# One exponential over four heads in place of two over two heads, in the two global attentions

## The diff under test

Scores of all four heads are written in a row, and one count of `s_done` releases one exponential over four heads. Scores of the next step wait for that one exponential. The two events that stood after each pair now both stand after the scores. The masking works on four heads at once.

```diff
-        e_done = [sem(f"{tag}e_done{i}") for i in range(2)]
+        e_done = sem(tag + "e_done")
...
-                for pr in range(2):
-                    wait_apart(pool, e_done[pr], i * NS + t + 1, fence)
-                    for kb, off, at in parts:
-                        if page == 1:
-                            tile = p[:, t % PSLOTS, 2 * pr:2 * pr + 2, at:at + P]
-                            pool.affine_select(out=tile, in_=tile, pattern=[[0, 2], [1, P]], compare_op=ALU.is_ge,
-                                               fill=0.0, base=0, channel_multiplier=-1).then_inc(cleared, 1)
...
+                wait_apart(pool, e_done, i * NS + t + 1, fence)
+                for kb, off, at in parts:
+                    if page == 1:
+                        tile = p[:, t % PSLOTS, :, at:at + P]
+                        pool.affine_select(out=tile, in_=tile, pattern=[[0, GRP], [1, P]], compare_op=ALU.is_ge,
+                                           fill=0.0, base=0, channel_multiplier=-1).then_inc(cleared, 1)
...
-                for pr in range(2):
-                    pe.wait_ge(e_done[pr], i * NS + t + 2)
+                pe.wait_ge(e_done, i * NS + t + 2)
...
-                    for pr in range(2):
-                        pe.wait_ge(e_done[pr], i * NS + t + 1)
-                        for kb, off, at in parts:
-                            for h in (2 * pr, 2 * pr + 1):
-                                rows = slice(64 * (h % 2), 64 * (h % 2) + R + 2)
-                                score = pe.matmul(psc[:, h, at:at + CH - off],
-                                                  ks[s][rows, h // 2 % NA, kb * P:(kb + 1) * P],
-                                                  qs[s][rows, qc, h // 2, off:CH], start=True, stop=True)
-                        score.then_inc(s_done, 1)
-                        some(pr, pr + 1)
+                    pe.wait_ge(e_done, i * NS + t + 1)
+                    for kb, off, at in parts:
+                        for h in range(GRP):
+                            rows = slice(64 * (h % 2), 64 * (h % 2) + R + 2)
+                            score = pe.matmul(psc[:, h, at:at + CH - off],
+                                              ks[s][rows, h // 2 % NA, kb * P:(kb + 1) * P],
+                                              qs[s][rows, qc, h // 2, off:CH], start=True, stop=True)
+                    score.then_inc(s_done, 1)
+                    some(0, 2)
...
-                    for pr in range(2):
-                        act.wait_ge(s_done, (i * NS + t) * 2 + pr + 2)
-                        if not static(i, 0) or t >= PSLOTS:
-                            act.wait_ge(pv_done, i * NS + t + 2 - PSLOTS)
-                        act.activation(p[:, t % PSLOTS, 2 * pr:2 * pr + 2, span(t)],
-                                       psc[:, 2 * pr:2 * pr + 2, span(t)],
-                                       ACT.Exp, scale=SC).then_inc(e_done[pr], 1)
+                    act.wait_ge(s_done, i * NS + t + 2)
+                    if not static(i, 0) or t >= PSLOTS:
+                        act.wait_ge(pv_done, i * NS + t + 2 - PSLOTS)
+                    act.activation(p[:, t % PSLOTS, :, span(t)], psc[:, :, span(t)], ACT.Exp, scale=SC).then_inc(e_done, 1)
```

More of the change, by code:

```diff
@@ L306, in masked @@
         def masked(t):
-            return sum(2 * (kb >= SUB * qc) for qc, parts in steps[:t] for kb, _, _ in parts)
+            return sum((kb >= SUB * qc) for qc, parts in steps[:t] for kb, _, _ in parts)
         def span(t):
@@ L351, in clear @@
                 qc, parts = steps[t]
-                for pr in range(2):
-                    wait_apart(pool, e_done[pr], i * NS + t + 1, fence)
-                    for kb, off, at in parts:
-                        if page == 1:
-                            tile = p[:, t % PSLOTS, 2 * pr:2 * pr + 2, at:at + P]
-                            pool.affine_select(out=tile, in_=tile, pattern=[[0, 2], [1, P]], compare_op=ALU.is_ge,
-                                               fill=0.0, base=0, channel_multiplier=-1).then_inc(cleared, 1)
[L359 to L362, removed]
+                wait_apart(pool, e_done, i * NS + t + 1, fence)
[4 more added lines that the diff above has]
+                                           fill=0.0, base=0, channel_multiplier=-1).then_inc(cleared, 1)
+                    else:
+                        for k in range(page, P, page):
+                            last = pool.memset(p[k:k + page, t % PSLOTS, :, at:at + k], 0.0)
+                        last.then_inc(cleared, 1)
             load(0, 0)
```

## The program it belongs to

```
att = jnp.einsum('bsgmd,btgd->bgmst', q, k) / scale
att = jnp.where(jnp.triu(jnp.ones((s, s), bool), 1), -jnp.inf, att)
att = jax.nn.softmax(att, axis=-1)
ctx = jnp.einsum('bgmst,btgd->bsgmd', att, v).reshape(b, s, DIM)
...
allowed = pages[None, :] <= pages[:, None]
scores = jnp.where(allowed[None, None], scores, jnp.finfo(scores.dtype).min)
attn = jax.nn.softmax(scores, axis=-1)
out = jnp.einsum('bhqk,bkhd->bqhd', attn, v).reshape(B, T, E)
```

## Baseline

| | before |
|---|---|
| time, median of 3 runs (lowest, highest) | 4732.59 us (4718.12, 4739.34) |
| time of the profiled execution | 4731.27 us |
| its span | 4729.8 us |
| TensorE busy | 3988.1 us (84%) |
| VectorE busy | 2983.5 us (63%) |
| ScalarE busy | 2498.5 us (53%) |
| GpSimd busy | 1582.1 us (33%) |
| stretch 600 to 900 us (inside `B_`): TensorE, VectorE, ScalarE busy | 284.88, 252.55, 226.01 us |
| stretch 600 to 900 us: granted TensorE clock | 0.97 of full speed |

### Its profile

The page is one execution under the profiler, slowest core; times in us unless marked ns, Lnnn a source line. Parts: engine busy times, 40 slices in busy tenths (PEclk is TensorE's granted clock), DMA queues, the critical chain, the costliest instruction groups (busy, mean ns, idle before and its releaser), DMA issues. The chain is left out here.

```text
span 4729.8 us, 80736 instructions
## 1 busy us (share of the span) xinstructions
PE 3988.1 (84%) x24868; PEld 2687.6 (57%) x24868; DVE 2983.5 (63%) x6105; ACT 2498.5 (53%) x4342; POOL 1582.1 (33%) x2150
## 2 busy tenths in 40 slices
PE   5999999962699999664999999957979798979798
PEld 2544444431699999432444444435767676767676
DVE  1888888822354454454887867827957544967656
ACT  1477777740354454221676767733556554546554
POOL 2223233214200000252122111116979402979700
PEclk8789999986899999886999978978989898989999
DMA  7322223132212111357033323134456312446511
GB/s 175 94 58 33 34 36 49 21 112 81 80 55 91 53 55 52 99 172 122 8 52 55 58 44 52 25 103 132 152 170 181 105 36 74 156 155 181 160 54 45
DMA packets 333304, 410.27 MB, mean 87 GB/s; under 512 B 41308, under 2 KB 242477, under 8 KB 330124
## 3 DMA queue, kind: packets, MB, share of 16 engines
q1 hardware_dynamic: 289868, 270.15, 18.1%
q0 software_dynamic: 38464, 131.41, 13.9%
q10 hardware_dynamic: 4608, 4.20, 0.3%
HBM read 248.58 MB, written 156.19 MB: 86 GB/s over the span
## 5 line engine op out<-in xcount | busy, mean ns | idle before, releaser
L606 DVE TENSOR_REDUCE G_mpart<-G_pm 128x1 f32<-128x512 f32 (+3 forms) x1024 | 618.2, 651 | 201.3 <-PE G_pm L495 193.8
L606 DVE TENSOR_REDUCE B_mpart<-B_pm 128x1 f32<-128x512 f32 (+3 forms) x1024 | 618.1, 651 | 163.5 <-PE B_pm L495 155.8
L585 ACT ACTIVATE G_p<-G_psc 128x1024 f32<-128x1024 f32 (+1 forms) x576 | 532.8, 977 | 149.5 <-PE G_psc L532 147.1
L585 ACT ACTIVATE B_p<-B_psc 128x1024 f32<-128x1024 f32 (+1 forms) x576 | 532.5, 977 | 134.0 <-PE B_psc L532 131.7
L495 PE MATMUL G_pm<-G_ks,G_qs 48*128 48x512 f32 (+3 forms) x1664 | 462.8, 421 | 99.0 <-DMA G_ks<-G_one 55.3
L495 PE MATMUL B_pm<-B_ks,B_qs 48*128 48x512 f32 (+3 forms) x1664 | 456.0, 413 | 73.7 <-DMA B_ks<-B_one 41.9
L495 PEld LDWEIGHTS G_pm<-G_ks,G_qs 48*128 48x128 f32 x1664 | 250.0, 209 | 419.5 <-DVE G_mpart L606 216.4
L1888 POOL TENSOR_SCALAR J_pr<-J_pr,J_rc 128x256 f32<-128x256 f32 x512 | 462.1, 923 | 70.3 <-DVE J_rc L2033 70.2
L495 PEld LDWEIGHTS B_pm<-B_ks,B_qs 48*128 48x128 f32 x1664 | 244.0, 202 | 387.1 <-DVE B_mpart L606 218.8
L510 PE MATMUL G_po<-G_p,G_v 128*32 128x512 f32 (+3 forms) x2560 | 322.3, 588 | 0.1
L510 PE MATMUL B_po<-B_p,B_v 128*32 128x512 f32 (+3 forms) x2560 | 311.2, 570 | 1.2 <-POOL B_p L357 1.1
(11 more groups left out here) (300 smaller groups left out, 7881.5 us busy)
## 6 DMA issues: line engine op xcount, KB each, us to landing
J_v<-lve SPq DMA_DIRECT2D x64, 520.0 KB, 4.0
J_k<-lkT SPq DMA_DIRECT2D x64, 512.0 KB, 5.3
lve<-I_v SPq DMA_DIRECT2D x64, 260.0 KB, 2.1
lqT<-I_tT SPq DMA_DIRECT2D x64, 256.0 KB, 2.4
lkT<-I_tT SPq DMA_DIRECT2D x64, 256.0 KB, 2.8
J_q<-lqT SPq DMA_DIRECT2D x64, 256.0 KB, 4.3
ein<-B_z SPq DMA_DIRECT2D x32, 307.0 KB
E_xin<-ein POOLq DMA_DIRECT2D x8, 1152.0 KB, 6.2
```

Source lines behind the costliest of these rows:

```text
L585: act.activation(p[:, t % PSLOTS, 2 * pr:2 * pr + 2, span(t)], psc[:, 2 * pr:2 * pr + 2, span(t)], ACT.Exp, scale=SC).then_inc(e_done[pr], 1)
L606: dve.tensor_reduce(mpart[:, heads[0] % 2, a:z, qb, kc], pm[slots[e]][:, 0:len(heads) * w].rearrange("p (h k) -> p h k", k=w), AX, ALU.max ...
```

## Expected

TensorE was taken as almost never free in the attentions, VectorE close behind. Iterations of 32 x 3.15 + 4 x 2.5 = 111 us, against 102 and 105.5, add 8 x (9 + 5.5) = 116 us: 4850 us, range 4785 to 4930.

## On the chip

Slower: a run takes 1.2% more time than it did.

The changed kernel takes 4785.27 us (median of 4 runs, 4782.88 to 4792.43), against 4735.35 us (4718.12 to 4739.34) for the kernel before on the same chip: a ratio of 1.012, 95% interval 1.0086 to 1.0155. The change costs some 50 us.

A forecast was written before the change was run, and what follows sets the result against it.

The forecast's parts named there:

- The removed work was small: In both attentions, one 2048-element exponential takes 1.88 us against 1.94 for two, saving some 0.06 us a step on ScalarE.
- The loop of 3.1 to 3.2 us: Each wide attention step: four scores 1.05 us, hand-overs perhaps 0.1 us each way, exponential 1.88 us, none overlapping.
- Four scores: TensorE's score matmuls of a wide step, put at about 3 x 0.22 + 0.39 = 1.05 us.
- The hand-overs: Between TensorE's scores and ScalarE's exponential in each step, put at perhaps 0.1 us each way.
- The sum over the steps: Per attention iteration, 32 x 3.15 + 4 x 2.5 = 111 us against 102 in B_ and 105.5 in G_; 116 us more overall.
- The four steps of half width: The four narrower steps of each attention iteration, said to stay near 2.5 us.
- long steps would not make up for the short ones: Over the attention steps, longer steps were not expected to offset the loss of short ones; 116 us more for the program.
- ScalarE has slack: In both attentions ScalarE isn't the limit, so the some 0.06 us a step removed there matters little.
- The rival outcome: In both attentions VectorE's pace hides the loop and 0.1 us a step comes back: 4705 us; faster by over 0.5%, chance 0.06.

## Afterwards

### Why the prediction was right in direction and wrong in size

The main cause is the one that was named: with one exponential over all four banks of scores, scores and exponential of a step can no longer overlap, and a closed loop of 2.70 us becomes the least that one wide step takes to the next. Two exponentials and two maskings were kept and only the two hand-overs closed (the scores wait for both exponentials of the step before, and both exponentials wait for all four scores): the kernel took 4812.5 us, 79 us more than with the row-maximum matmuls moved alone and 1.0165 times the kernel before (interval 1.0099 to 1.0231). One of the hand-overs alone cost 54 us (4788.3 us, the scores waiting for both exponentials) or 33 us (4767.1 us, the exponentials waiting for all four scores), and halving the exponential's length in the changed kernel, which leaves out half of the exponentials, took 45 of the 50 lost us away (4740.0 us). Of the 62 us by which the two attentions grew in the profiled executions, 16 were left when both kernels had half exponentials. Moving the two lots of row-maximum matmuls (the "events") behind the scores, which the change also does, cost nothing (4733.1 us, 1.0008).

**The removed work was small: right.** The one exponential over 2048 elements takes 1.88 us, as estimated from 1.02 and 0.59 us for 1024 and 512, against 1.94 us for two. With the shorter hand-over, merging gave back 27 us over a kernel with the same waits, two exponentials and two maskings. The maskings went from 256 of 0.41 us to 128 of 0.63 us in the first attention, 23 us less of GpSimd, and nothing waited for them before or after for more than a few us.

**The loop of 3.1 to 3.2 us: its mechanism right, its size wrong.** This is the first of two steps that failed. Four scores were put at 3 x 0.22 + 0.39 = 1.05 us; they take 0.73. The 0.22 came from a row of three score matmuls, 0.83 us long, in the midst of which a matmul for the row maxima also ran. Heads lie in rows 0 to 49 and 64 to 113 of the array in turn, and matmuls of two neighbouring heads run side by side. In the changed kernel's trace the first two scores of a step start at 985.738 and 985.742 us and the other two 0.34 us later. One pair takes 0.49 us (the kernel before), two pairs 0.73:

```profile
972.94 0.49 PE L532 MATMUL B_psc<-B_qs,B_ks 50*128 50x512 f32 x2
```

The Trainium skill, TensorEngine Tiling (Array Packing), section Tiling Modes, lists a mode in which the array is two tiles of 64 rows each, and says that different tiles can run matmuls in parallel; the trace agrees, with two matmuls started 4 ns apart. The hand-overs were put at 0.1 us each way and are 0.04 and 0.05. So the loop is 0.05 + 0.73 + 0.04 + 1.88 = 2.70 us.

**The sum over the steps: wrong in its form.** The prediction put 32 loops of 3.15 us in place of an iteration's mean steps. This is the second step that failed. With the true 2.70 us that sum would have made the kernel faster, since the mean step before was 2.83 us in the first attention and 2.93 in the second: 8 x (32 x 2.70 + 4 x 2.5) is 771 us for an attention that took 815 or 844. So the right direction came out of this sum by luck, since the loop had been put 0.45 us too long. The four steps of half width, put near 2.5 us, took 2.91 us before and 3.04 after. A loop is a floor under each step and not a new mean: 147 of 574 steps were under 2.5 us before and 41 are after, and 227 now stand between 2.7 and 2.8. Steps that were under 2.7 us grew by 107 us in all; the others shrank by 45. With only the row-maximum matmuls moved, which costs nothing, the same steps grew by 24 and the others shrank by 21, so part of both figures is mere scatter. The claim that long steps would not make up for the short ones held: 62 us are left.

**ScalarE has slack: true of the body, not of the end of each attention.** In the last 20 steps, where TensorE has no more row maxima to compute for a later iteration and VectorE does nothing, two exponentials back to back were the limit before, 1.98 us a step. There the loop shows in full: 37.6 us became 54.9 us in the first attention, 39.0 became 54.4 in the second, about half of what both attentions lost. Part of that is the clock: TensorE idled 0.98 or 1.40 us in the steps of 2.70 us, its granted clock was 0.75 over the stretch where it had been 1.00, and at 1.2 GHz four scores took 1.22 us and the step 3.20. These slow steps are 4 of the 17 us in the first attention and 2 of the 15 in the second. Over the whole program the loss does not need the clock: with only the scores waiting for both exponentials, the mean granted clock is 0.900 in a span of 4779.1 us, and with only the row-maximum matmuls moved it is 0.900 in 4728.6 us. In the changed kernel it is 0.893 against 0.899; what that difference adds outside the last steps was not separated.

**The rival outcome, that VectorE and its three banks of row-maximum scores set the pace and hide the loop: they hid it in part.** Steps that already lasted longer than 2.7 us did not grow on the whole (45 us less in all). Every execution of the changed kernel was slower than every one of the kernel before beside it, so the rival's 4705 us did not come.

What stays open: with half the exponential, the changed kernel still takes 30 us more than the kernel before with the same halving, of which 7 us were found. Letting the scores wait for both exponentials costs 54 us with a loop of 2.62 us, as much as the change with 2.70. Inside the two attentions it stays 12.6 us below the change (1706.3 against 1718.9 us); the rest of the program, which is the same in both, took 9.1 us more, and why is not known.

### What to carry to other kernels

Where one engine writes several PSUM banks and another empties them, and there is only one set of banks, the grain of the hand-over is what overlaps them: an operation over all banks saves a fixed cost (here 0.06 us) and closes the loop "fill, hand over, empty, hand over". Add up that loop and hold it against the distribution of the steps, not against their mean: the steps below it pay. Then look for a stretch where the other work has run out, since there the loop is paid in full, and a matmul engine left idle in it can lose its clock on top.

The Trainium skill, PSUM — Partial Sum Buffer, section "PSUM bank collisions raise a hardware error", asks that semaphores guard PSUM by bank and quadrant (32 partitions); one count for each pair of banks, as the kernel before has it, meets that. No run here shows a collision.

### What the runs showed of the hardware

- Four matmuls of 50 rows and 512 columns, heads in rows from 0 and from 64 in turn, took 0.73 us together at the full clock, two 0.49 us, one alone 0.39 us, and four 1.22 us at 1.2 GHz. The two of a pair started 4 ns apart.
- ScalarE's start after the last of these matmuls came 0.04 us later, TensorE's first matmul after the exponential 0.05 us, and 0.15 us in the two kernels where TensorE had to wait for two counts; whether the second wait is the cause was not isolated.
- With TensorE idle 0.98 or 1.40 us in steps of 2.70 us, the granted clock was 0.75 over 54 us and 0.50 in stretches of them (busy 43.15 us of 54), and steps of 2.70 us stand again between steps of 3.20; with steps of 1.98 us and 34.76 us busy of 37 it stayed at 1.00.
